# One tile for the high and low halves of the last 53 nodes in a graph network's sums

### What is the reference?

```python
x = x + _L0_gnn_ref(_layernorm(x), edge_index, ...)      # one sum over edges, then a product
x = x + _L0_ffn_ref(_layernorm(x)[None], ...)[0]         # attention over 64 slices
x = x + _L1_gnn_ref(_layernorm(x), edge_index, ...)      # four sums over edges, two products
x = x + _L1_ffn_ref(_layernorm(x)[None], ...)[0]         # top-2 mixture of 8 experts

def _hconv(x, W, b, src, dst, n):                        # twice in _L1_gnn_ref
    xt = x @ W
    m = segment_sum(xt[src], dst, n) * Binv[:, None]
    return segment_sum(m[dst], src, n) * Dinv[:, None] + b
```

### Which lines change?

The last tile of the contracted axis gets both halves: high halves of the 53 nodes in partitions 0 to 63, low halves in partitions 64 to 127 of the same 256 columns. The counts of these nodes must then stand twice, in partitions 0 to 63 and 64 to 127 of the last tile. So:

- `quarter_pe` has 49 instead of 50 matmuls; `columns_pe` in its last block 9 instead of 10 per quarter, the merged one first; `rows_pe` in its last block has for the last tile a matmul of 256 columns instead of 512.
- A new ACT copy `tail_rows_act`, ten times: partitions 0 to 63 of the last tile of `ats` to partitions 64 to 127, 320 columns, once per half superblock. PE waits for it (`t_rows`) before the last matmul of a quarter, and SP before it stores the superblock.
- A new POOL copy `tail_columns_pool`, once, in the last superblock: 53 columns of all 25 tiles, so that the transposed blocks have the nodes twice as well. SP waits for it (`t_cols`) before the last store; it stands in POOL's list ahead of the fourth `normalise_pool`.
- The instructions that make the halves handle 64 partitions of the last tile, and its low half goes to partitions 64 to 127 (`high`, `low_half`).

```diff
+        def tail_rows_act(act, b, h):
+            act.wait_ge(q_ev.sem, q_ev.at(min(QB * b + AHEAD * (h + 1), QUADS)))
+            at = slice(h * HALF, (h + 1) * HALF)
+            nc.scalar.copy(ats[b % 2][P // 2:P, NC - 1, at], ats[b % 2][0:P // 2, NC - 1, at]).then_inc(t_rows.sem, 1)
+
+        def tail_columns_pool(pool):
+            pool.wait_ge(t_rows.sem, t_rows.at(2 * NSB))
+            last = ats[(NSB - 1) % 2]
+            pool.tensor_copy(last[:, :, SB - P // 2:SB - P // 2 + LAST], last[:, :, SB - P:SB - P + LAST]
+                             ).then_inc(t_cols.sem, 1)
...
+        def high(c):
+            return slice(0, P if c < NC - 1 else P // 2)
+
+        def low_half(halves_of, c):
+            return halves_of[:, c, F:2 * F] if c < NC - 1 else halves_of[P // 2:P, c, 0:F]
...
-                last = nc.vector.tensor_tensor(XH2[:, c, F:2 * F], Z[:, c, 0:F], XH2[:, c, 0:F], ALU.subtract)
+                last = nc.vector.tensor_tensor(low_half(XH2, c), Z[high(c), c, 0:F], XH2[high(c), c, 0:F], ALU.subtract)
...
-                for c in range(5):
+                if k == 4:
+                    nc.tensor.matmul(bank, source[:, NC - 1, fh * P:fh * P + P], MB[:, 4, 4, h * HALF:h * HALF + w],
+                                     start=False, stop=False)
+                for c in range(5 if k < 4 else 4):
...
-                for c in range(5):
+                if k == 4:
+                    nc.tensor.matmul(ps[j][:, 0:F], MB[:, 4, 4, j * P:(j + 1) * P], source[:, NC - 1, 0:F],
+                                     start=False, stop=False)
+                for c in range(5 if k < 4 else 4):
...
-            lo_, hi_ = part_of * 50 // 8, (part_of + 1) * 50 // 8
+            lo_, hi_ = part_of * 49 // 8, (part_of + 1) * 49 // 8
...
+                    pe.wait_ge(t_rows.sem, t_rows.at(2 * b + h + 1))
...
+                            if s in (1, 17) and (b, s) != (NSB - 1, 17):
+                                tail_rows_act(act, b, s // 16)
+                            if b * QB + s + AHEAD == QUADS:
+                                tail_rows_act(act, NSB - 1, 1)
...
-                        sp.wait_ge(q_ev.sem, q_ev.at(min(QB * (b + 1), QUADS)))
+                        sp.wait_ge(t_rows.sem, t_rows.at(2 * b + 2))
+                        if b == NSB - 1:
+                            sp.wait_ge(t_cols.sem, t_cols.at(1))
...
                     for g in range(4):
+                        if g == 3:
+                            tail_columns_pool(pool)
                         normalise_pool(pool, l2_rt, l2_sc, g)
```

More of the change, by code:

```diff
@@ L216, in build @@
         i_st, i_io = x_gr[0], x0
+        t_rows, t_cols = f_src, f_st
         l4_st, l4_rt, l4_sc, l4_z, v_out = (tally(n) for n in (
@@ L642, in low_rows_dve @@
                 for c in range(5 * g, 5 * g + 5):
-                    last = nc.vector.tensor_copy(XH2[:, c, 0:F], Z[:, c, 0:F])
+                    last = nc.vector.tensor_copy(XH2[high(c), c, 0:F], Z[high(c), c, 0:F])
                 step(last)
             for c in range(5 * g, 5 * g + 5):
-                last = nc.vector.tensor_tensor(XH2[:, c, F:2 * F], Z[:, c, 0:F], XH2[:, c, 0:F], ALU.subtract)
+                last = nc.vector.tensor_tensor(low_half(XH2, c), Z[high(c), c, 0:F], XH2[high(c), c, 0:F], ALU.subtract)
             last.then_inc(a_in.sem, 1)
@@ L1083, in columns_pe @@
                                                 start=(k == 0 and c == 0 and part == 0),
-                                                stop=(k == 4 and c == 4 and part == 1))
+                                                stop=(k == 4 and c == 3 and part == 1))
                 if k == 4:
@@ L1093, in rows_pe @@
                     free(j)
-                for c in range(5):
+                if k == 4:
+                    nc.tensor.matmul(ps[j][:, 0:F], MB[:, 4, 4, j * P:(j + 1) * P], source[:, NC - 1, 0:F],
+                                     start=False, stop=False)
+                for c in range(5 if k < 4 else 4):
                     last = nc.tensor.matmul(ps[j][:, :], MB[:, k, c, j * P:(j + 1) * P], source[:, 5 * k + c, :],
-                                            start=(k == 0 and c == 0), stop=(k == 4 and c == 4))
+                                            start=(k == 0 and c == 0), stop=(k == 4 and c == 3))
                 if k == 4:
@@ L1204, in quarter_pe @@
                     pe.wait_ge(a_in.sem, a_in.at(c // 5 + 1))
-                if m == 49:
+                if m == 48:
                     for c_, from_, to_, at in PIECES[h]:
@@ L1208, in quarter_pe @@
                         for x_ in range(2):
+                            feature, lane_ = (x_ * F, 0) if 5 * b + c_ < NC - 1 else (0, x_ * P // 2)
                             nc.tensor.matmul(bank[:, at:at + to_ - from_],
-                                             XH2[:, 5 * b + c_, x_ * F + fh * P:x_ * F + fh * P + P],
-                                             ident16[:, from_:to_], start=False, stop=False)
+                                             XH2[:, 5 * b + c_, feature + fh * P:feature + fh * P + P],
+                                             ident16[:, lane_ + from_:lane_ + to_], start=False, stop=False)
+                    pe.wait_ge(t_rows.sem, t_rows.at(2 * b + h + 1))
                 last = nc.tensor.matmul(bank, XH2[:, c, part * F + fh * P:part * F + fh * P + P],
-                                        ats[b % 2][:, c, h * HALF:h * HALF + w], start=(m == 0), stop=(m == 49))
+                                        ats[b % 2][:, c, h * HALF:h * HALF + w], start=(m == 0), stop=(m == 48))
             if part_of == 7:
@@ L1945, in mean_rows @@
                 dve.sem_inc(a_ev.sem, 1)
-                step(nc.vector.tensor_copy(XH2[:, n, 0:F], t))
-                nc.vector.tensor_tensor(XH2[:, n, F:2 * F], t, XH2[:, n, 0:F], ALU.subtract
+                step(nc.vector.tensor_copy(XH2[high(n), n, 0:F], t[high(n)]))
+                nc.vector.tensor_tensor(low_half(XH2, n), t[high(n)], XH2[high(n), n, 0:F], ALU.subtract
                                         ).then_inc(x2_in.sem, 1)
@@ L1987, in second_dve @@
                 for c in range(5 * g, 5 * g + 5):
-                    last = nc.vector.scalar_tensor_tensor(XH[:, c, F:2 * F], Z[:, c, 0:F], FIX,
-                                                          XH[:, c, 0:F], ALU.mult, ALU.subtract)
+                    last = nc.vector.scalar_tensor_tensor(low_half(XH, c), Z[high(c), c, 0:F], FIX,
+                                                          XH[high(c), c, 0:F], ALU.mult, ALU.subtract)
                 last.then_inc(a_in.sem, 1)
@@ L2198, in second_act @@
                     act.wait_ge(l_z.sem, l_z.at(c + 1))
-                    nc.scalar.activation(XH[:, c, 0:F], Z[:, c, 0:F], ACT.Identity, scale=FIX
+                    nc.scalar.activation(XH[high(c), c, 0:F], Z[high(c), c, 0:F], ACT.Identity, scale=FIX
                                          ).then_inc(l_hi.sem, 1)
```

4 lines of the change are left out of this document (2 added, 2 removed).

### What did one profiled run look like?

One profiled execution on the slowest core, in us unless ns is written; L12 is line 12 of the kernel. 1 busy time (PEld: TensorE's weight loads), 2 busy tenths in 40 slices (PEclk: granted clock), 3 DMA queues, 4 the chain that ended last, 5 costly groups with the idle time before them and its releaser, 6 DMA issues.

```text
span 1283.0 us, 20175 instructions
## 1 busy us (share of the span) xinstructions
PE 1215.5 (95%) x7443; PEld 844.8 (66%) x7443; DVE 580.3 (45%) x1594; ACT 484.5 (38%) x1189; POOL 199.9 (16%) x205
## 2 busy tenths in 40 slices
PE   3799999999999999999999999999999979989995
PEld 2577777755468444467777544457777768878884
DVE  6987877587736231123333333223333646222221
ACT  6866566468724878810000010001212342212221
POOL 3000000033200000000000000000000233667664
PEclk8699999999999999999999999999999899989998
DMA  6033123400011345565556455587658575666773
GB/s 205 18 129 130 48 82 129 170 4 1 1 64 66 103 151 150 145 152 127 130 128 147 128 155 154 154 185 163 156 109 226 156 212 126 138 130 148 152 149 65
DMA packets 256966, 159.94 MB, mean 125 GB/s; under 512 B 172832, under 2 KB 243951, under 8 KB 256732
## 3 DMA queue, kind: packets, MB, share of 16 engines
q1 hardware_dynamic: 245788, 143.58, 41.0%
q0 software_dynamic: 11072, 14.97, 6.6%
HBM read 82.15 MB, written 36.35 MB: 92 GB/s over the span
## 4 chain that ended last, share of the span: by engine, by line
PE 80%; DVE 8%; DMA 4%; ACT 3%; issue 2%; POOL 1%; DVEq 0%; ACTq 0%; POOLq 0%; SPq 0%
PE bank L1081 21%; PE bank L1095 19%; PE bank L1212 11%; PE bank L2396 6%; PE bank L1903 6%; PE bank L1116 2%; PE bank L1326 2%; PE bank L532 2%; PE bank L1556 2%; PE bank L1339 2%; DMA out<-weights,first_places 2%; PE bank L1231 1%; ACT wn L2207 1%; DMA weights<-in_L_ffn_W 1%; PE bank L1808 1%
## 5 line engine op out<-in xcount | busy, mean ns | idle before, releaser
L1095 PE MATMUL bank<-weights 128*128 128x512 f16 x1250 | 271.1, 379 | 1.0 <-DVEq L1945 0.9
L1081 PE MATMUL bank<-weights,agg_in_out 128*128 128x320 f16 (+1 forms) x2000 | 268.6, 296 | 0.0
L1081 PEld LDWEIGHTS bank<-weights,agg_in_out 128*128 128x128 f16 x2000 | 195.7, 98 | 70.4
L1095 PEld LDWEIGHTS bank<-weights 128*128 128x128 f16 x1250 | 121.9, 98 | 149.3 <-DVEq L1945 2.1
L1212 PE MATMUL bank<-weights,agg_in_out 128*128 128x320 f16 (+1 forms) x1000 | 162.0, 300 | 2.0 <-issue 1.3
L910 POOL TENSOR_TENSOR shift<-shift,rstd 128x5 f32<-128x5 f32 x15 | 3.6, 243 | 853.2 <-ACT rstd L915 853.2
L543 ACT CAST weights<-bank 128x500 f16<-128x500 f32 x157 | 110.5, 724 | 61.8 <-PE bank L532 61.6
L2255 ACT ACTIVATE weights<-bank,weights 128x128 f32<-128x128 f32 (+1 forms) x156 | 55.9, 410 | 171.6 <-PE bank L1903 171.5
L2396 PE MATMUL bank<-weights 128*128 x448 | 112.3, 399 | 2.9 <-ACT weights L2255 2.6
L1903 PE MATMUL bank<-wk,weights 128*128 128x128 f32 (+1 forms) x624 | 108.9, 330 | 4.1 <-DMA weights<-in_L_ffn_W 3.9
L1212 PEld LDWEIGHTS bank<-weights,agg_in_out 128*128 128x128 f16 x1000 | 92.8, 99 | 29.2 <-issue 3.4
(11 more groups left out here) (428 smaller groups left out, 1487.5 us busy)
## 6 DMA issues: line engine op xcount, KB each, us to landing
weights<-counts_source_target SPq DMA_DIRECT2D x50, 800.0 KB, 4.6
counts_source_target<-weights SPq DMA_DIRECT2D x5, 4000.0 KB, 13.2
weights<-in_L_ffn_W SPq DMA_DIRECT2D x39, 512.0 KB, 4.0
weights<-in_L_ffn_W SPq DMA_DIRECT2D x4, 1024.0 KB, 5.7
residual<-in_x SPq DMA_DIRECT2D x4, 640.0 KB, 5.4
rows_and_gates<-normed SPq DMA_DIRECT2D x1, 1980.0 KB, 9.2
out<-residual SPq DMA_DIRECT2D x1, 1792.0 KB
first_rows_and_gates<-normed SPq DMA_DIRECT2D x1, 1320.0 KB, 6.0
```

Source lines behind the costliest of these rows:

```text
L1081: last = nc.tensor.matmul(bank, source[:, 5 * k + c, part * F + fh * P:part * F + fh * P + P], MB[:, k, c, h * HALF:h * HALF + w], start=( ...
L1095: last = nc.tensor.matmul(ps[j][:, :], MB[:, k, c, j * P:(j + 1) * P], source[:, 5 * k + c, :], start=(k == 0 and c == 0), stop=(k == 4 an ...
```

### What were the times without the change?

| what | value |
|---|---|
| median of 3 runs | 1280.49 us (1277.82 to 1282.42) |
| the profiled execution | 1284.81 us, of which 1283.0 us span |
| PE / DVE / ACT / POOL busy | 1215.5 / 580.3 / 484.5 / 199.9 us |
| mean granted TensorE clock | 0.969 |

### What was predicted before the run?

PE, busy 95% of the span and without gaps in the sums, was taken as the bound. First sum 2.66 + column sums 5.31 + row sums 4.79 - POOL copy 0.2 = 12.56 us; 1280.49 - 12.56 = 1268 us, range 1264.5 to 1273.

### Faster or slower?

New time over old: 0.9914, so faster.

The changed kernel takes 1268.16 us (median of 7 runs, 1265.98 to 1273.83); the kernel before, on the same chip beside it, 1279.62 (7 runs, 1277.37 to 1282.42). The ratio is 0.9914, with a 95% interval from 0.9888 to 0.9940. The forecast was 1268.0. The profiled execution of the changed kernel took 1267.33 us, with a span of 1265.6.

A forecast was written before the change was run, and what follows sets the result against it.

The forecast's parts named there:

- Distance in place of duration: First and column sums: each removed matmul saves its uninterrupted-run distance, 135.9 ns at 320 columns; 2.66 and 5.31 us.
- The narrow matmuls: Row sums: matmuls narrowed from 512 to 256 columns save 106.5 ns each; 45 count, 4.79 us.
- The rival that the row sums give nothing: Row sums: 256-column matmul keeps the pace of 512, or ACT and DVE set it; 4.79 us missing, 1272.7; chance 0.06.
- Five of fifty worth nothing: First row sum's first group: PE waits behind ACT's degree counts, so five narrowed matmuls save nothing.
- The POOL copy: Behind the first sum's last quad: copy of 25 x 53 elements takes 1.5 us, PE loses 0.2 us.
- The hold of DVE: Token turn: DVE's L1249 is held until 0.28 us after POOL's copy ends, with 0.39 us of slack.
- The rival on the other side: Token turn: slow POOL copy delays DVE and PE; gain gone at 14.0 us; chance 0.02 same, 0.01 slower.
- Work beside other work: First sum: ten ACT copies of 0.43 us hide in ACT's 61.6 us idle; PE's waits and stores cost 0.
- the store's 4.7 us of slack: Last store of the first sum leaves about 2 us later; SP's 6.7 us wait for PE shrinks to 4.7, cost 0.
- The total: All sums: 2.66 + 5.31 + 4.79 - 0.2 = 12.56 us gained, from 1280.49 to 1268 us.

The follow-up runs named there:

- the other execution of before: Kernel before, with ACT's last degree count of each group moved behind that group's sums, an edit behind the first sum: 1278.52 us (one run).
- The pair of kernels with the moved count: ACT's last of five degree counts moved behind the same group's sums, in the changed kernel (1264.87 us) and in the kernel before (1278.52 us).
- the first experiment: Changed kernel with added copies, waits and halves kept, removed matmuls put back in number and width: 1280.2 us, ratio 1.0007 to the kernel before.
- the product's: Changed kernel with POOL's copy made as a product with ones, one instruction with two inputs: 1273.03 us (one run).

### Why was the prediction right?

- **Distance in place of duration.** The first sum was to give 2.66 us and gave 2.66; the column sums 5.31 and gave 2.66 + 2.66 = 5.32. For the first sum so close a fit is in part luck: counted from the other execution of before (195.54 us) it gave 2.49. The mean duration in the groups, 296 to 300 ns, would have given more than twice that for the 60 matmuls; the uninterrupted runs of the earlier trace rows gave the right size.
- **The narrow matmuls.** 4.79 us were forecast, and 2.14 + 2.67 = 4.81 came. In the second row sum 25 of them gave 2.67, or 106.8 ns each, so that a matmul of 256 columns takes 216.2 - 106.8 = 109.4 ns. The Trainium skill's sustained distances (page "TensorE: Matmul & The Clock Gate", section "Back-to-back issue gap": 131 ns at 512 columns, 81 at 128) would have allowed at most 50 ns each, an estimate (131 - 81); the trace doesn't agree. The rival that the row sums give nothing has fallen with it.
- **Five of fifty worth nothing.** The step rested on one wait of 0.91 us in the trace of before. The pair of kernels with the moved count shows it: 2.14 with ACT's count in the way, 2.67 without. What I had not seen is that the same count also held the pace of the next 20 matmuls, by some 0.8 us. It cost the forecast nothing, as it is there before and after.
- **The POOL copy.** Mis-sized: 1.5 us was put in, 1.29 came, and the loss of 0.2 us was 0. The rate read from the two copies of the earlier trace rows (0.84 ns an element and 0.18 us) gives 1.29; the addition for short runs was not needed. That these two rows were the right ones is luck in part: the trace of before has a third POOL copy, L651, which takes 673 ns for 512 elements, and with it in place of the 607 the same sum gives 1.49. The hold of DVE was right to the 0.28 us. The rival on the other side needed 14 us.
- **Work beside other work.** The ACT copies were put at 0.43 us and take 0.46; they, the waits and the stores cost 0, as the first experiment shows for all of them at once, in the first sum within some 0.2 us. Of the store's 4.7 us of slack 4.2 are left in the trace; it was not tried by itself.
- **The total.** 12.56 us were forecast for the change, 12.79 are found in the five sums, and the medians differ by 11.5, in an interval of the ratio that reaches from 7.7 to 14.3 us (0.0060 and 0.0112 of 1279.6). That the median came within 0.2 us of the forecast is luck: the forecast started from 1280.49, 0.9 above the median beside it, and the medians differ by 1.1 less than forecast. The difference of the two profiled executions, 17.5 us, would have been the wrong number to explain: 4.8 us of it came from the attention and from behind the last sum.

What stays open is that last stretch, behind the last column sum. Its instructions are the same in all kernels here, yet the profiles have it between 266.65 and 273.55 us. In the longest, the product's, the chain stays with POOL's transfers to the end, as told above; why it does there, and what makes the other differences (266.65 to 271.85 us, which the number of these transfers does not order), was not followed. Most of the scatter between runs may lie there, which is not shown.

### What carries over to other kernels?

Where one engine runs without gaps, a removed instruction is worth the length of an uninterrupted run over its count, and nothing at all where the engine then stands behind another's late release; look for such a place in the timeline, because it is also where the next gain lies. Work added to engines with idle time is free when it is issued several steps before it is wanted, but a POOL instruction that runs beside a DVE line reading two tiles should be kept short, or cut into several: here copies of 1.29 us cost PE nothing, one or three of them, and one product of 2.40 us cost 0.86. Compare profiles stage by stage before explaining a difference: a single execution may carry microseconds that belong to no edit.

### What was not expected of the hardware?

**A dip of the clock in one execution.** The attention of the kernel before was 1.7 us longer than in every other profile here (169.05 to 169.09 us). The windows view has one stretch, of the kernel before and then of the changed one at the same instructions:

```profile
371.20:374.40 3.20, 3.18 (x10) 1.90 (x11) 0.42 (x1) 0.37 (x1) 0.00 (x0) 0.51 0.00 0
```

```profile
368.70:370.50 1.80, 1.78 (x10) 1.25 (x11) 0.42 (x1) 0.37 (x1) 0.00 (x0) 1.00 0.00 0
```

Ten matmuls at a granted clock of 0.51, the level of 1.2 GHz, take 3.18 us, and 1.78 at 1.00. That is 1.4 of the 1.7 us; the eight matmuls behind, which begin in the dip, take 2.10 us in place of 1.89. PE was busy without a gap through the stretch and in the 7 us before it, with the same instructions in both, and the other profiles don't have the dip. What set it off is not shown.

**A higher clock that gave nothing.** In the first 3.4 us of the first sum the clock was 0.50 in the profile of the changed kernel, and 1.00 in that of the same kernel with the count moved, an edit that lies far behind. In the 6 us before, PE was busy for 3.73 us at a mean granted clock of 0.78 in the first and for 3.51 us at 0.95 in the second, with short gaps between the quads in both. Windows of the first, then of the second, and a little later in the second's timeline:

```profile
55.00:58.40 3.40, 3.31 (x13) 1.96 (x14) 3.40 (x12) 3.40 (x8) 0.00 (x0) 0.50 0.00 0
```

```profile
55.00:58.40 3.40, 3.29 (x25) 2.41 (x26) 3.40 (x12) 3.40 (x9) 0.00 (x0) 1.00 0.00 0
```

```profile
61.10 0.99 PE L1238 MATMUL bank<-weights,agg_in_out 128*128 128x320 f16 x6 [1.32 <-DVE agg_in_out L664]
```

PE gets through 25 matmuls in place of 13, and then waits 1.32 us, and a little later 1.15 us, for DVE's low halves, which it did not in the first. The stage takes 193.07 us against 193.05. So the pace of the first quarter is set by DVE's making of the halves about as much as by PE, and a faster start of PE was lost in that wait.
